# Convolution block and scan on one core: loops written out, x sums moved to PSUM, early y sums moved ahead

## The edit

Six loops that ran on the engines' own counters become straight code (taps on SyncE, the convolution on TensorE, taking results out on ScalarE, the warm and main steps of the scan). The loads of the last 32 channels of pair 1 are issued in turns 0, 1, 3, 4, 5, 7, 8, 9 instead of 0 to 7. The x sum of pair 1 moves from an SBUF tile of four channels to a PSUM tile of two, and TensorE sums 32 of its channels instead of 24, the last 16 of these in two parts around the first two turns. The y of the first three groups of pair 0 is summed into an SBUF tile (the former x tile) between the norms of pair 0. At the end of the convolution VectorE's weight step, its first scaled y and the weight matmuls on TensorE come earlier.

```diff
-ON_TENSOR = (C - LOAD, 24)
+EARLY_Y = 3
+X_TURNS = (0, 1, 3, 4, 5, 7, 8, 9)
+ON_TENSOR = (C - LOAD, C // 2)
...
+        y_part = arena[:, x_chunk_at:x_chunk_at + QUAD * 2 * ROWS2].rearrange("p (c n) -> p c n", c=QUAD)
...
-        x_sum = [means[0], bank_h[1][:, 512:512 + BOTH]]
+        x_sum = [means[0], bank_t[:, 0:BOTH]]
+        x_total = bank_tw[:, 0:2 * BOTH].rearrange("p (c q) -> p c q", c=2)
...
-            with rolled(eng, 0, WARM, WARM_STEP) as i:
+            for i in range(0, WARM, WARM_STEP):
...
-                with rolled(eng, 1, F_IN, MAIN_STEP) as i:
+                for i in range(1, F_IN, MAIN_STEP):
...
-            with rolled(sp, TAP_RING, C, TAP_RING) as i:
+            for i in range(TAP_RING, C, TAP_RING):
                 for k in range(TAP_RING):
                     load_taps(i + k, i + k, k)
...
                     for i in (0, CONV_RING):
                         keep_ring(m, g, half, i)
-                        late = g * GROUP + i
-                        if late < HALF:
-                            load_x(act, 1, HALF + late, SQUARES, x_late_in[late // SQUARES])
+                        turn = (g * GROUP + i) // TAP_RING
+                        if turn in X_TURNS:
+                            late = X_TURNS.index(turn)
+                            load_x(act, 1, HALF + late * SQUARES, SQUARES, x_late_in[late])
+                        if turn == 2:
+                            act.wait_ge(x_summed, 2)
+                            nc.scalar.activation(x_part, x_sum[1], ACT.Copy).then_inc(x_part_kept, 1)
                         square_x(EARLY_SQUARES + 2 * g + i // CONV_RING)
...
-            act.wait_ge(x_summed, 2)
-            nc.scalar.activation(x_part, x_sum[1], ACT.Copy).then_inc(x_part_kept, 1)
...
-                chunks = [flat(inner[:, 1, c:c + SQUARES]) for c in range(start, end, SQUARES)]
                 for c in range(start, end, SQUARES):
                     second_x(dve, c)
-                if start == ON_TENSOR[1]:
-                    link(add(x_chunk, chunks[0], chunks[1]))
-                    chunks = chunks[2:]
-                for chunk in chunks:
-                    link(add(x_chunk, x_chunk, chunk))
+                    pairs = [flat(inner[:, 1, k:k + 2]) for k in (c, c + 2)]
+                    if c == ON_TENSOR[1]:
+                        dve.wait_ge(x_part_kept, 1)
+                        link(add(x_total, pairs[0], pairs[1]))
+                    else:
+                        for pair in pairs:
+                            link(add(x_total, x_total, pair))
                 if end == C:
-                    link(add(x_chunk[:, 0:2], x_chunk[:, 0:2], x_chunk[:, 2:4]))
-                    link(add(x_mean, x_chunk[:, 0], x_chunk[:, 1]))
-                    dve.wait_ge(x_part_kept, 1)
-                    link(add(x_mean, x_mean, x_part))
+                    link(add(x_mean, x_total[:, 0], x_part))
+                    link(add(x_mean, x_mean, x_total[:, 1]))
...
+            def sum_early(g, quads=(0, 1)):
+
+                part = by_batch(y_part)
+                for quad in quads:
+                    dve.wait_ge(conv_kept, g * GROUP + (quad + 1) * QUAD)
+                    if g:
+                        link(add(part, part, conv_at(0, g, quad * QUAD)))
+                    elif quad:
+                        link(add(part, conv_at(0, 0, 0), conv_at(0, 0, QUAD)))
...
-            x_parts = (24, 32, 40, 52, C)
+            x_parts = (32, 40, 48, 56, C)
             for j in range(3, GROUPS):
                 norm_x(0, j)
                 n = EARLY_SQUARES + 2 * (j - 3)
                 sum_x2(n)
+                if j > 4:
+                    sum_early(j - 5)
                 sum_x2(n + 1)
                 if j > 3:
                     sum_x(x_parts[j - 4], x_parts[j - 3])
-            sum_conv(0, 0)
...
-            sum_conv(0, 1)
             inverse(1, inverse_x, x_variance)
             for j in range(3):
                 norm_x(1, j)
-                sum_conv(0, j + 2)
+                sum_conv(0, j + EARLY_Y)
             norm_x(1, 3)
-            sum_conv(0, 5)
...
+            centre_weights()
             inverse(2, r_slots[:, 0], r_slots[:, 0])
-            sum_conv(1, 5)
-            sum_conv(1, 6)
-            centre_weights()
...
-            for n in range(AHEAD):
-                scale_y(n, n)
+            scale_y(0, 0)
+            sum_conv(1, 5)
+            sum_conv(1, 6)
+            scale_y(1, 1)
...
-            add_x(1, LATE_LOAD, ON_TENSOR[1] - LATE_LOAD, False, True)
+            add_x(1, LATE_LOAD, GROUP, False, False)
             pe.wait_ge(halo_zeroed, 1)
             conv(0, 0, 0, True)
             conv(0, TAP_RING, 1)
-            with rolled(pe, 2 * TAP_RING, 14 * TAP_RING, CONV_TURN) as i:
+            add_x(1, LATE_LOAD + GROUP, GROUP, False, True)
+            for i in range(2 * TAP_RING, 14 * TAP_RING, CONV_TURN):
...
-            with rolled(pe, 0, 15 * TAP_RING, CONV_TURN) as i:
+            for i in range(0, 12 * TAP_RING, CONV_TURN):
                 for t in range(16, 16 + HALO_RING):
                     conv(1, i + (t - 16) * TAP_RING, t)
...
             last.then_inc(setup_pe, 1)
+
+            for t in range(28, 31):
+                conv(1, (t - 16) * TAP_RING, t)
```

More of the change, by code:

```diff
@@ L1 @@
-from contextlib import ExitStack, contextmanager
+from contextlib import ExitStack
 import concourse.bass as bass
@@ L96 @@
 RAW_COLS = HID + H + C + 2 * C + HID + H
[L99 to L103, removed]
 def build(nc, xa, x_blocks, taps, dw_b, ln_g, ln_b, w1t, b1, w2t, b2, ls, wt, vt, gamma, beta, out):
@@ L399, in _ @@
                 load_x(sp, 1, k * LATE_LOAD, LATE_LOAD, x_in[k])
-            with rolled(sp, TAP_RING, C, TAP_RING) as i:
+            for i in range(TAP_RING, C, TAP_RING):
                 for k in range(TAP_RING):
                     load_taps(i + k, i + k, k)
-            with rolled(sp, 0, C, TAP_RING) as i:
+            for i in range(0, C, TAP_RING):
                 for k in range(TAP_RING):
@@ L689, in keep_conv @@
                         keep_ring(m, g, half, i)
-                        late = g * GROUP + i
-                        if late < HALF:
-                            load_x(act, 1, HALF + late, SQUARES, x_late_in[late // SQUARES])
+                        turn = (g * GROUP + i) // TAP_RING
[5 more added lines that the diff above has]
+                            nc.scalar.activation(x_part, x_sum[1], ACT.Copy).then_inc(x_part_kept, 1)
                         square_x(EARLY_SQUARES + 2 * g + i // CONV_RING)
                     return
-                with rolled(act, 0, GROUP, CONV_RING) as i:
+                for i in range(0, GROUP, CONV_RING):
                     keep_ring(m, g, half, i)
@@ L718, in _ @@
                 keep_conv(1, g, g % 2)
-            with rolled(act, 2, GROUPS - 2, 2) as i:
+            for i in range(2, GROUPS - 2, 2):
                 for k in range(2):
@@ L919, in sum_conv @@
                     dve.wait_ge(conv_kept, m * C + g * GROUP + (quad + 1) * QUAD)
-                    if g:
+                    if (m, g, quad) == (0, EARLY_Y, 0):
+                        link(add(acc, by_batch(y_part), conv_at(0, g, 0)))
+                    elif g:
                         link(add(acc, acc, conv_at(m, g, quad * QUAD)))
@@ L996, in _ @@
             dve.wait_ge(squares_taken, 1)
+            norm_x(1, 4)
             sum_conv(0, 6)
-            norm_x(1, 4)
             sum_conv(0, 7)
@@ L1002, in _ @@
             dve.wait_ge(var_ready, 3)
+            norm_x(1, 5)
             sum_conv(1, 0)
-            norm_x(1, 5)
             sum_conv(1, 1)
-            sum_conv(1, 2)
             norm_x(1, 6)
             norm_x(1, 7)
-            sum_conv(1, 3)
+            for g in range(2, 4):
+                sum_conv(1, g)
             dve.wait_ge(normed1, NP * C)
@@ L1277, in conv @@
                         pe.wait_ge(conv_kept, k - CONV_RING + 1)
-                    elif j == CONV_RING - 1:
-                        pe.wait_ge(x_part_kept, 1)
                     for shift in range(2):
```

## The computation

```python
x = x + conv_ref(_ln_c(x), ...)            # _ln_c: mean and variance over the 64 channels
    # y = depthwise conv 7x7 + dw_b; y = layernorm over channels * ln_g + ln_b
    # y = (gelu(y @ w1.T + b1) @ w2.T + b2) * ls
t = tokens(x)                              # B x (T*F) x 64
t = t + ffn_ref(_ln_t(t), ...)
    # Wx = batchnorm(t @ W.T) * gamma + beta
    # scan over the positions: y = sigmoid(Wx[t] + y @ V.T)
x = from_tokens(t)
```

## Baseline

| | before |
|---|---|
| time, median of 3 | 739.47 us (737.29 to 740.72) |
| time of the profiled execution | 741.58 us |
| its span | 739.8 us |
| TensorE matmul busy | 677.2 us (92%) |
| TensorE weight load busy | 395.2 us (53%) |
| VectorE busy | 610.4 us (83%) |
| ScalarE busy | 491.6 us (66%) |
| GpSimd busy | 345.4 us (47%) |
| mean granted TensorE clock | 0.975 |
| HBM traffic | 136.19 MB, mean 184 GB/s |

### Profiler output for the unedited kernel

The page is one execution under the profiler, slowest core; times in us unless marked ns, Lnnn a source line. Parts: engine busy times, 40 slices in busy tenths (PEclk is TensorE's granted clock), DMA queues, the critical chain, the costliest instruction groups (busy, mean ns, idle before and its releaser), DMA issues.

```text
span 739.8 us, 11968 instructions
## 1 busy us (share of the span) xinstructions
PE 677.2 (92%) x2955; PEld 395.2 (53%) x2955; DVE 610.4 (83%) x1007; ACT 491.6 (66%) x852; POOL 345.4 (47%) x289
## 2 busy tenths in 40 slices
PE   6987889799999799999999999999999998799992
PEld 5876668577778534444444444444444433466661
DVE  5899799999983588888888888888888877888887
ACT  6445667355556587777777777777777774588872
POOL 1655668376988213233223322232223226029995
PEclk9998999899999999999999999999999999899997
DMA  9958897466777113444444444444445444739995
GB/s 372 381 129 205 230 237 191 122 176 189 203 192 196 51 43 101 120 149 135 142 132 146 139 144 131 141 146 138 135 130 155 137 139 171 300 155 347 420 396 202
DMA packets 77235, 136.19 MB, mean 184 GB/s; under 512 B 14832, under 2 KB 49200, under 8 KB 75904
## 3 DMA queue, kind: packets, MB, share of 16 engines
q1 hardware_dynamic: 69152, 121.26, 49.7%
q0 software_dynamic: 6880, 10.01, 6.2%
q10 hardware_dynamic: 1152, 4.33, 2.3%
HBM read 92.08 MB, written 33.80 MB: 170 GB/s over the span
## 4 chain that ended last, share of the span: by engine, by line
PE 72%; DVE 15%; DMA 7%; issue 3%; ACT 1%; POOL 1%; DVEq 0%; SPq 0%; ACTq 0%; POOLq 0%
PE bank_h L1334 16%; PE bank_oy L1366 15%; PE bank_h L1417 10%; PE bank_tw L1359 8%; PE bank_h L1281 7%; DMA arena<-in_taps 5%; DVE arena L844 4%; PE bank_oy L1255 4%; PE bank_oy L1324 4%; PE bank_tw L1316 4%; PE bank_h L1283 3%; DVE bank_tw L844 2%; DVE field L906 2%; DMA arena<-field 1%; DVE arena L354 1%
## 5 line engine op out<-in xcount | busy, mean ns | idle before, releaser
L611 POOL TENSOR_TENSOR arena<-t_var,half 128x8 f32<-128x8 f32 x64 | 105.7, 1652 | 260.5 <-DVE t_var L1040 260.5
L1281 PE MATMUL bank_h<-field,arena 128*128 (+1 forms) x512 | 139.8, 396 | 23.6 <-DMA arena<-in_taps 13.3
L746 ACT ACTIVATE arena<-bank_h,b_all 128x1024 f32<-128x1024 f32 x128 | 136.5, 1131 | 0.0
L1334 PE MATMUL bank_h<-y_t,w_c 64*128 64x512 f32 x512 | 127.5, 616 | 0.6 <-ACT arena L746 0.6
L1366 PE MATMUL bank_oy<-arena,w_s 128*64 128x512 f32 x512 | 124.0, 605 | 0.6 <-DVE arena L1104 0.6
L1281 PEld LDWEIGHTS bank_h<-field,arena 128*128 128x128 f32 x512 | 97.8, 196 | 48.6 <-issue 31.9
L674 ACT ACTIVATE field<-bank_h,dwb 128x256 f32<-128x256 f32 (+1 forms) x128 | 60.8, 475 | 75.8 <-PE bank_h L1283 75.5
L380 POOL DMA_DIRECT2D arena<-field x128 | 78.9, 622 | 49.8 <-PE bank_h L1283 27.9
L1176 DVE SCALAR_TENSOR_TENSOR bank_h<-field,bn,bank_h 128x256 f32<-128x256 f32 (+1 forms) x188 | 75.9, 459 | 13.2 <-PE bank_h L1417 12.2
L354 POOL TENSOR_TENSOR arena<-arena,field 128x1024 f32<-128x1024 f32 x30 | 69.5, 2383 | 25.4 <-ACT field L801 25.4
L1283 PE MATMUL bank_h<-arena 96*128 96x256 f32 x256 | 78.3, 387 | 0.0
(11 more groups left out here) (143 smaller groups left out, 978.8 us busy)
## 6 DMA issues: line engine op xcount, KB each, us to landing
arena<-in_taps SPq DMA_DIRECT2D x128, 192.0 KB, 3.1
arena<-in_x_blocks SPq DMA_DIRECT2D x64, 256.0 KB, 2.6
t_dram<-arena SPq DMA_DIRECT2D x64, 256.0 KB, 3.0
arena<-t_dram SPq DMA_DIRECT2D x32, 512.0 KB, 6.3
out<-arena SPq DMA_DIRECT2D x32, 512.0 KB, 5.2
arena<-r_dram SPq DMA_DIRECT2D x120, 128.0 KB, 2.9
arena<-field POOLq DMA_DIRECT2D x128, 73.5 KB, 3.5
field<-in_xa SPq DMA_DIRECT2D x8, 1056.0 KB, 12.0
```

Of the source, the lines that this page charges most:

```text
L611: pool.tensor_tensor(r, t_var[:, (k - 5) % 4, :].rearrange("p (t g) -> p t g", g=2), half[:].rearrange("p (t g) -> p t g", g=2), ALU.pow). ...
L746: nc.scalar.activation(hidden[:, kk % 2, q, :], bank_h[q][:], ACT.Gelu_apprx_tanh, bias=b1_all[:, q:q + 1]).then_inc(gelu_done, 1)
L1281: pe.matmul(conv_out[j], tap_ring[:, j, shift * P:(shift + 1) * P], strips[:, m, c, :, :, shift:shift + R_OUT], start=(shift == 0), stop=F ...
L1334: last = pe.matmul(bank_h[q][:, g * BLOCK:(g + 1) * BLOCK], w1_c[gp, q * P:(q + 1) * P], y_t[gp, kk, :], start=True, stop=True)
```

## Measured

The changed kernel took 32,621.33 us (median of 4, 32,611.39 to 32,627.38) against 740.1 us before (median of 4): a ratio of 44.07 (95% interval 43.89 to 44.25). No stage became 44 times slower. The kernel ran a second scan that the execution before never entered.

What follows compares the result with a forecast made beforehand. The prediction took TensorE to set the pace, in the convolution from 46 to about 250 us and in the scan. Terms of -6, -4, +1 and -2 us took 739.5 to 728.5 us, predicted as 729 us, range 719 to 739.

Steps and rivals of the forecast that it cites:

- The scan is at TensorE's pace, so its loops give nothing.: Scan after the convolution: TensorE sets its pace, so writing out its loops was counted as no gain.
- The way to slower: Longer straight code fetched late, early y adds keep the variance late, stall stays, 3.6 us added: 744 us; chance slower 0.07.
- The sum of -11 us: Whole kernel: -6, -4, +1 and -2 us, taking 739.5 us to 728.5 us.
- The variance of pair 1 ready 10 us earlier, and the 5.2 us stall gone (-6 us).: Convolution, group 6: x sums in PSUM give the second x variance sooner, ending TensorE's wait on ScalarE: -6 us.
- The 28 matmuls missing from 120 to 150 us before, worth 6.6 us, all laid to the stall.: Convolution: 100 matmuls in 120 to 150 us against 128 in 180 to 210 us, put down to ScalarE's late root.
- The first scaled y earlier (-4 us).: Convolution's end: VectorE scales y ahead of two groups of y sums, weight matmuls three turns earlier; 3.9 us wait: -4 us.
- Fewer waits for taps (-2 us).: Convolution: written-out loop turns and loads spread over ten turns may shorten 11.0 us of waits for taps: -2 us.
- The 16 added matmuls (+1 us).: TensorE's eight extra channels: 16 matmuls of about 0.22 us, 3.6 us, mostly in a wait for taps: +1 us.

## Looking back

### Why the prediction was wrong

The prediction was 729 us, with 719 to 739 as its range and a chance of 0.07 for slower. The measured time is 32,621 us. The main cause is a wrong branch in code that the diff does not show: writing out the loop over the scan's main steps turned its step number from a loop register into a plain integer, `main_v` chose the previous state by that type, TensorE multiplied a stale state in every main step but the first of each of the two strips, the closing comparison failed, and the kernel's serial scan, which makes all 16,384 steps again one by one, ran: 31,881 us behind the flag that sends the kernel there. That one line alone in the kernel before gave 32,620.85 us; the change with that loop put back took 729.54 us, and with the loop written out and the test widened so that every later step takes the step before it, 726.74 us. These two lie near the forecast, but the forecast was for the kernel as changed, and its sum came out partly by luck, as shown below.

**"The scan is at TensorE's pace, so its loops give nothing."** This is the step that failed, twice over. It put the scan's loops at nothing by costing them as timing only, and did not ask what else reads the loop variable. The code that had to be read is short: what is called with f in the loop, and which branch the kernel takes on data at its end. Nor is the scan at TensorE's pace: with the loop TensorE was busy 94 to 95% of the 30 us from 660 us (115 matmuls before, 116 with the loop put back), yet with straight code, at the same granted clock of 1.00, it did 136 in them, because a step fell from about 2.1 to 1.79 us. A busy share near 100% with the engine's instructions overlapped does not show that its rate is reached. By the traces, that this gave no time has another reason: GpSimd's 30 adds into the output tiles, 2.4 us each and back to back, end at about 719 us with either form, and VectorE's last two adds 2.2 us behind them. The trace of the kernel before had it already: GpSimd's adds ran without a gap from 661.2 to 730.6 us, and VectorE's ended at 732.8. The Trainium skill (SBUF — State Buffer, SBUF: two separate sides) says that a VectorE instruction with two SBUF inputs and a GpSimd instruction that reads SBUF share a pair of ports, and that whichever starts first holds it for its whole length while the other waits. The trace agrees that VectorE waits: the first of its two adds took 15.0 us beside GpSimd's adds and 4.9 us where it started when GpSimd was nearly done, the second 1.2 us both times. It also shows that VectorE got no place between two of GpSimd's adds; its first add ended 1.1 us behind the last of them in both kernels.

**The way to slower** that was named (longer code fetched late, and pair 1's variance kept late so that TensorE's stall stays, 744 us) held neither the wrong state nor the serial scan. A way with a price of 31,881 us was in the kernel, and had to be among the rivals.

**The sum of -11 us** (6 from a stall of TensorE, 4 at the end of the convolution, 2 from waits for tap matrices, less 1 for added matmuls) can be judged ahead of the scan, where the changed kernel and the two kernels without the defect run the same code. The start of the batch norm's total, shortly ahead of the scan, in the kernel before, as changed, with the loop put back and with the test widened:

```profile
631.40 1.90 DVE bn L1155
```

```profile
623.90 1.90 DVE bn L1163
```

```profile
620.28 1.90 DVE bn L1170
```

```profile
621.09 1.90 DVE bn L1163
```

It came 7.5, 11.1 and 10.3 us earlier, where 11 were forecast. One code does not give one number here: the two other profiled kernels with the code of the kernel before ahead of the scan had it at 632.7 and 637.7 us. And the terms fared unevenly, so the sum is in part right by luck:

- *The variance of pair 1 ready 10 us earlier, and the 5.2 us stall gone (-6 us).* The step to the variance missed, the gain came in part. The last operation on the variance started at 137.1 us with the loop put back, 139.6 with the test widened and 141.7 in the kernel as changed, against 141.5: 4.3 and 1.8 us earlier, and 0.2 later. Four x sums of a group on PSUM did take 3.0 us, but the y and square sums between SBUF operands on the same chain took up to 4.3 us for one, and in the kernel as changed VectorE waited 5.8 us for ScalarE's squares. From 120 to 150 us the stall was gone with the loop put back and in the kernel as changed, though its variance came no earlier, and 3.4 us long with the test widened. From 60 to 150 us TensorE did 334, 332 and, as changed, 319 matmuls of the convolution instead of 313; at 30/128 us each, their pace from 180 to 210 us before, that is worth 4.9, 4.5 and 1.4 us.
- *The 28 matmuls missing from 120 to 150 us before, worth 6.6 us, all laid to the stall.* Part of them is the clock. From 120 to 150 us before, a matmul took 0.241 us of busy time at a granted clock of 0.89, from 180 to 210 us 0.221 us at 1.00: over 100 matmuls about 2 of the 6.6 us. Such a clock stands without that stall too: the kernel as changed had 0.89 from 90 to 120 us, where TensorE waited 5.4 us for taps and not for ScalarE.
- *The first scaled y earlier (-4 us).* About as forecast. TensorE's wait for it fell from 3.9 to 0.7 us, and the first matmul of the MLP started at 243.1 us with the loop put back, 243.8 with the test widened and 246.7 as changed, instead of 254.3.
- *Fewer waits for taps (-2 us).* Not shown: 11.8 us with the loop put back, 7.5 with the test widened and 15.4 as changed, against 11.0 before.
- *The 16 added matmuls (+1 us).* They took 4.0 to 4.7 us of busy time. From 60 to 90 us, where they stand, the convolution did 96 to 106 matmuls against 98 before, so no loss shows.

Together these say what the rest of the change is worth, about 2%; in the measured time of 32,621 us it does not show.

### What to carry to other kernels

Before a loop is written out, look for code that asks what kind of thing the loop variable is; such a test can change what the kernel computes while its diff shows only a loop header, and a kernel that checks itself hides it in a repair branch. Price every branch that the kernel takes on data (here 31,881 us against a kernel of 740) and give it a place among the ways to slower. And when a stage is to be sped up, look at the engine that finishes behind it: here GpSimd's adds ended at about 719 us whether a step of the scan took 2.11 or 1.79 us.

### What the runs showed of the hardware

- Straight code against an engine loop with five steps of four lanes in its body: 1.79 against 2.11 us a step, with the same matmuls, VectorE operations and activations on the same data. In the chain of waits of the kernel with the loop the steps start at 661.17, 663.29, 665.40, 667.51, 669.61 and 671.73 us, so every step is longer and not only the one at a loop's end. The Trainium skill (Runtime: NRT & Kernel Launch, Instruction fetch mechanics) names as a reason to write loops out the stall at a taken branch whose target is not in the fetched pages; the direction agrees, but the even steps show that here such stalls are not where the time lay. What in the body costs it was not tried.
- In the serial scan the granted clock stood at 0.50, the 1.2 GHz level, from 740 us to the end, as this window of the changed kernel shows:

```profile
740.00:1000.00 260.00, 52.77 (x124) 23.88 (x124) 31.28 (x73) 14.33 (x24) 32.13 (x24) 0.50 0.43 12
...
2000.00:32500.00 30500.00, 9543.29 (x32818) 8208.71 (x32818) 3709.95 (x16431) 4320.24 (x16394) 13.38 (x10) 0.50 0.00 1
```

TensorE was busy 20 to 31% there, in short bursts between waits. At that clock a ring of three engines with nothing to overlap took 1.84 us a step, although its three instructions are busy only 0.58 + 0.22 + 0.26 = 1.06 us.
